# Two attention and expert layers on eight cores: later weights loaded step by step, and TensorE's dummy products taken out

## The diff under test

The fill steps leave TensorE's list; all other steps keep their order and banks. SyncE's requests for later weights wait for steps of TensorE: attn_a's output weights for the fourth scores, the gate weights and the router for the first head's transposes, the V weights of attn_b for the fourth head's, its K and Q weights for the eighth's, and the experts' down weights and attn_b's output weights for the twelfth's. What was one transfer of 1536 KB is three of 512 KB with a semaphore each, and that of 1728 KB is two.

```diff
--- before.py
+++ after.py
@@ -40,37 +40,36 @@
 ORDER = {
     "pe": """
-        fill:31 x_t:0=0 qk:1=1 qk:3=2 fill:6 qk:0=3 qk:2=4 scores:0=5,6 scores:1=7,1 scores:2=3,0 scores:3=4,5 v:1=2
+        x_t:0=0 qk:1=1 qk:3=2 qk:0=3 qk:2=4 scores:0=5,6 scores:1=7,1 scores:2=3,0 scores:3=4,5 v:1=2 v:2=6 qk:4=1
...
@@ -258,7 +257,8 @@
         loaded_x = [sem(f"loaded_x{b}") for b in range(BATCH)]
         loaded_a = [sem(f"loaded_a{j}") for j in range(PIECES)]
         loaded_o = [sem(f"loaded_o{i}") for i in range(2)]
-        loaded_b = sem("loaded_b")
+        loaded_b = [sem(f"loaded_b{w}") for w in range(3)]
+        loaded_d = sem("loaded_d")
         loaded_e = sem("loaded_e")
         stored = sem("stored")
         consts = sem("consts")
@@ -397,6 +397,9 @@
         def load_piece(eng, j):
             eng.dma_start(piece(raw_w, j), piece(attn_a, j)).then_inc(loaded_a[j], 16)
 
+        def load_b(eng, w):
+            eng.dma_start(raw_w[:, w * WIDTH:(w + 1) * WIDTH], attn_b[:, w * WIDTH:(w + 1) * WIDTH]).then_inc(loaded_b[w], 16)
+
         def load_o(eng, layer, weights):
             eng.dma_start(raw_o[layer][:, :, :].rearrange("p j n -> p (j n)"), weights[:, 3 * WIDTH:4 * WIDTH])\
                .then_inc(loaded_o[layer], 16)
@@ -407,15 +410,26 @@
             for j in (4, 5, 3):
                 load_piece(eng, j)
             eng.dma_start(x_flat[:, TILES * P:2 * TILES * P], x_in[1]).then_inc(loaded_x[1], 16)
+
+            eng.wait_ge(scores_made, 4)
             load_o(eng, 0, attn_a)
-            eng.dma_start(raw_e[:, :, :, :].rearrange("p w a n -> p (w a n)"), experts).then_inc(loaded_e, 16)
+            eng.wait_ge(turn_made, 1)
+            gates = 2 * FBLOCKS * P
+            eng.dma_start(raw_e[:, 0:2, :, :].rearrange("p w a n -> p (w a n)"), experts[:, 0:gates]).then_inc(loaded_e, 16)
             eng.dma_start(raw_r[:, :], wr).then_inc(loaded_e, 16)
-            load_o(eng, 1, attn_b)
-
-
+
+
+            eng.wait_ge(turn_made, 4)
             eng.wait_ge(a_lo_done, PIECES)
             eng.wait_ge(qk_made, max(COUNT["qk", n] for n in range(PLAIN)))
-            eng.dma_start(raw_w[:, :], attn_b[:, 0:3 * WIDTH]).then_inc(loaded_b, 16)
+            load_b(eng, 2)
+            eng.wait_ge(turn_made, 8)
+            load_b(eng, 1)
+            load_b(eng, 0)
+            eng.wait_ge(turn_made, 12)
+            eng.dma_start(raw_e[:, 2, :, :].rearrange("p a n -> p (a n)"), experts[:, gates:gates + FBLOCKS * P])\
+               .then_inc(loaded_d, 16)
+            load_o(eng, 1, attn_b)
 
             for b in range(BATCH):
                 eng.wait_ge(added, COUNT["add", STAGES - BATCH + b])
@@ -498,7 +512,7 @@
 
             def second_high(job):
                 w, c = job
-                eng.wait_ge(loaded_b, 16)
+                eng.wait_ge(loaded_b[w], 16)
                 eng.activation(half(w_hi[1], w, c), half(raw_w, w, c), ACT.Copy, scale=SCALE if w == 0 else 1.0)\
                    .then_inc(b_hi_done, 1)
 
@@ -764,6 +778,7 @@
                     eng.wait_ge(weighed, COUNT["weigh", k])
                 else:
                     eng.wait_ge(gated, COUNT["hidden", k])
+                eng.wait_ge(loaded_d, 16)
                 add_to_sum(expert_stage(u), ("down", k), hid[:, k % HID, :], raw_e[:, 2, f, :]).then_inc(down_made, 1)
 
             each_step("pe", {"fill": fill, "x_t": x_t, "v": v, "qk": qk, "scores": scores, "turn": turn, "av": av,
```

More of the change, by code:

```diff
@@ L73 @@
-        down:34 down:35""",
+        x_t:0=0 qk:1=1 qk:3=2 qk:0=3 qk:2=4 scores:0=5,6 scores:1=7,1 scores:2=3,0 scores:3=4,5 v:1=2 v:2=6 qk:4=1
+        qk:5=4 v:3=5 qk:7=2 v:0=6 x_t:1=7 turn:0=0 qk:6=4 turn:3=3 turn:2=0 scores:5=7,1 scores:4=5,4 turn:1=0 v:6=1
+        qk:9=6 turn:5=5 qk:8=4 qk:10=0 turn:4=3 turn:7=7 turn:6=2 av:0=1 scores:6=4,7 scores:7=2,3 scores:8=5,1
+        scores:9=7,6 turn:8=3 turn:11=2 qk:12=0 turn:10=3 av:2=4 av:1=6 av:3=7 turn:13=4 turn:9=5 qk:11=2 out:0=6
+        out:3 out:1 turn:12=5 v:5=7 turn:15=3 out:2 turn:14=0 scores:11=4,1 scores:12=5,2 scores:10=0,7 av:5=4 av:6=3
@@ new lines @@
+        av:7=1 av:4=7 turn:18=3 out:5 turn:16=4 turn:17=0 out:6 out:7 turn:19=7 out:4 turn:22=1 qk:15=5 qk:13=2 v:7=6
+        turn:23=7 qk:14=5 v:4=3 x_t:2=1 turn:20=6 scores:15=2,0 scores:13=7,4 scores:14=1,5 turn:21=3 logits:0=0
+        gate_up:1=6 gate_up:2=2 av:9=5 av:11=7 av:10=4 av:8=0 turn:25=1 gate_up:4=3 gate_up:3=5 turn:24=6 gate_up:5=1
+        gate_up:0=7 gate_up:6=0 gate_up:7=4 turn:27=6 turn:30=7 out:10=5 out:8 turn:26=2 turn:28=1 out:11 out:9
+        turn:29=7 turn:31=2 cw_t:0=6 av:12=3 av:15=2 av:13=6 av:14=7 out:12 spread:5=4 spread:3=3 spread:4=1 out:13
@@ new lines @@
+        out:15 out:14 spread:8=0 gate_up:8=6 spread:2=7 spread:6=2 spread:7=3 down:0=1 down:4 down:5 spread:1=4
+        down:3 down:2 down:1 x_t:3=5 down:6 down:7 down:8 gate_up:9=7 logits:1=2 gate_up:11=4 gate_up:10=3
+        gate_up:14=6 gate_up:13=0 gate_up:15=5 x_t:4=1 gate_up:12=2 gate_up:17=7 cw_t:1=3 gate_up:16=4 spread:10=0
+        qk:17=1 spread:11=3 spread:15=5 spread:13=2 qk:16=0 spread:12=6 qk:18=5 v:8=3 scores:17=2,1 scores:16=7,0
+        scores:18=3,5 qk:20=4 spread:17=1 qk:19=6 down:10=0 down:11 spread:16=1 down:15 down:13 spread:14=7 down:17
@@ new lines @@
+        scores:19=6,4 scores:20=2,7 turn:32=1 qk:21=5 down:14 down:9 down:16 down:12 turn:34=3 turn:35=6 turn:33=2
+        qk:23=1 v:11=0 qk:22=4 turn:37=5 x_t:5=7 v:10=6 scores:21=0,3 scores:22=4,2 turn:36=6 v:9=5 qk:25=7 qk:26=3
+        turn:38=0 qk:24=5 v:15=1 turn:39=4 scores:23=0,6 scores:24=5,2 av:17=7 av:18=3 av:16=7 turn:43=4 turn:41=0
+        qk:27=7 turn:45=3 v:12=1 turn:40=0 turn:44=3 scores:26=6,7 scores:25=0,2 scores:27=4,5 av:20=1 av:19=3
+        turn:42=7 turn:47=6 qk:29=1 qk:28=2 turn:46=7 qk:30=0 v:14=6 v:13=5 turn:50=7 av:23=4 av:21=3 av:22=2
@@ new lines @@
+        scores:28=1,0 scores:29=5,4 turn:54=3 turn:51=2 turn:48=6 out:21=7 qk:31=3 out:16 out:19 turn:49=6 turn:55=1
+        out:23 out:18 out:17 out:22 turn:53=4 out:20 turn:52=6 scores:31=3,5 scores:30=2,0 av:25=1 av:26=4 av:24=7
+        av:27=6 x_t:6=2 turn:57=0 turn:59=4 turn:58=3 turn:60=6 logits:2=2 gate_up:19=5 gate_up:23=4 turn:61=0
+        gate_up:18=2 turn:63=6 turn:62=3 turn:56=0 gate_up:20=7 av:30=1 av:29=6 av:31=0 av:28=3 cw_t:2=5 gate_up:21=2
+        out:24=0 out:30 out:25 out:31 out:27 spread:21=1 spread:19=3 spread:20=5 spread:23=6 out:28 out:26
@@ new lines @@
+        spread:22=7 out:29 gate_up:24=2 gate_up:22=5 gate_up:26=1 gate_up:25=3 down:21=4 spread:26=0 x_t:7=5 down:18
+        spread:25=2 spread:24=6 down:19 logits:3=5 gate_up:27=6 gate_up:28=1 gate_up:30=7 down:20 gate_up:29=3
+        down:24 down:22 gate_up:32=5 gate_up:31=2 cw_t:3=0 down:25 gate_up:33=1 down:26 spread:29=6 spread:31=3
+        down:23 spread:30=7 spread:28=0 spread:33=2 down:27=1 gate_up:35=7 down:30 spread:35=0 gate_up:34=4
+        spread:32=6 spread:34=5 down:31 down:33 down:29 down:32 down:28 down:34 down:35""",
```

## What the kernel has to compute

```python
# x: (16, 256, 128) float32; 16 heads of 64; 16 experts of width 64, top 2, and a shared expert of width 128
x = x + attn_a(layernorm(x), w_q, w_k, w_v, w_o)            # causal softmax attention
x = x + ffn(layernorm(x), Wr, Wg, Wu, Wd, Sg, Su, Sd)
x = x + attn_b(layernorm(x), Wq, Wk, Wv, Wpost)             # full attention, gelu ahead of Wpost, X + P
x = x + ffn(layernorm(x), Wr, Wg, Wu, Wd, Sg, Su, Sd)       # the same expert weights again

def ffn(xf, ...):
    shared = silu(xf @ Sg) * (xf @ Su) @ Sd
    probs = softmax(xf @ Wr); the two largest weigh the experts (cw)
    routed = sum over experts of (silu(xf @ Wg[e]) * (xf @ Wu[e]) @ Wd[e]) * cw[:, e]
    return routed + shared
```

## Baseline

| | |
|---|---|
| median of 2 runs | 214.95 us (214.59 to 215.31) |
| profiled execution, time of its own | 214.0 us |
| span of its slowest core (core 3) | 212.2 us |
| spans of the eight cores | 192.3, 194.7, 211.6, 212.2, 211.7, 211.7, 211.3, 212.0 us |
| PE, DVE, ACT, POOL busy on core 3 | 207.4, 152.9, 134.5, 80.6 us |
| DMA on core 3 | 6.82 MB, nearly all within the first 30 us |

### Its profile

One profiled execution on the slowest core, in us unless ns is written; L12 is line 12 of the kernel. 1 busy time (PEld: TensorE's weight loads), 2 busy tenths in 40 slices (PEclk: granted clock), 3 DMA queues, 4 the chain that ended last, 5 costly groups with the idle time before them and its releaser, 6 DMA issues.

```text
span 212.2 us, 5006 instructions; the slowest of 8 cores (192.3 to 212.2 us)
## 1 busy us (share of the span) xinstructions
PE 207.4 (98%) x1637; PEld 185.1 (87%) x1637; DVE 152.9 (72%) x536; ACT 134.5 (63%) x424; POOL 80.6 (38%) x122
## 2 busy tenths in 40 slices
PE   7999999999999999999999999999999999999995
PEld 7889888887988997999999989697789879799994
DVE  0289667779798584678889787788548867577772
ACT  2489988795889633023798767588969276463320
POOL 5105746649852741101017144907931373001000
PEclk9998888888888888888888888888888889999999
DMA  5995170000000000000000000000000000000000
GB/s 154 231 276 222 34 264 3 2 0 5 0 2 3 0 0 5 0 3 0 0 3 2 5 0 0 3 0 0 3 0 5 2 0 3 0 0 3 2 28 25
DMA packets 2185, 6.82 MB, mean 32 GB/s; under 512 B 368, under 2 KB 880, under 8 KB 1904
## 3 DMA queue, kind: packets, MB, share of 16 engines
q1 hardware_dynamic: 1728, 5.71, 9.2%
q10 hardware_dynamic: 432, 0.79, 1.3%
HBM read 6.23 MB, written 0.26 MB: 31 GB/s over the span
## 4 chain that ended last, share of the span: by engine, by line
PE 88%; issue 7%; POOL 2%; DVE 1%; POOLq 0%; ACT 0%; DVEq 0%
PE bank L706 14%; PE bank L667 13%; PE bank L679 13%; PE bank L693 13%; PE bank L598 9%; PE bank L599 9%; PE bank L600 9%; PE bank L595 3%; PE bank L644 2%; PE bank L758 2%; POOL probs L468 1%; PE bank L620 1%; PE bank L737 0%; POOLq L200 0%; DVE x L880 0%
## 5 line engine op out<-in xcount | busy, mean ns | idle before, releaser
L872 DVE COPY probs_t<-bank 128x384 f32<-128x384 f32 (+1 forms) x64 | 38.4, 616 | 13.2 <-PE bank L679 12.5
L468 POOL TENSOR_TENSOR probs<-probs,rec 128x512 f32<-128x512 f32 x32 | 32.5, 1040 | 40.3 <-DVE rec L865 40.3
L473 POOL TENSOR_TENSOR probs<-probs,rec 128x128 f32<-128x128 f32 x64 | 33.4, 552 | 33.0 <-DVE rec L865 33.0
L679 PE MATMUL bank<-ident,probs 128*128 128x128 f32 x224 | 36.9, 305 | 0.0
L540 ACT ACTIVATE probs<-bank,negmax 128x256 f32<-128x256 f32 x64 | 29.6, 478 | 9.1 <-DVE negmax L850 7.0
L679 PEld LDWEIGHTS bank<-ident,probs 128*128 128x128 f32 x224 | 29.0, 154 | 4.0 <-issue 2.4
L693 PE MATMUL bank<-probs_t,values 128*64 128x256 f32 (+1 forms) x256 | 30.9, 400 | 0.0
L540 ACT ACTIVATE probs<-probs,negmax 128x128 f32<-128x128 f32 x64 | 28.3, 450 | 0.6 <-DVE negmax L858 0.4
L693 PEld LDWEIGHTS bank<-probs_t,values 128*64 128x64 f32 x256 | 18.8, 153 | 10.1 <-issue 1.2
L580 ACT ACTIVATE silu_s<-bank 128x256 f32<-128x256 f32 x31 | 11.6, 384 | 22.9 <-PE bank L600 12.4
L850 DVE TENSOR_REDUCE negmax<-bank 128x2 f32<-128x512 f32 x32 | 20.9, 680 | 4.7 <-PE bank L667 4.7
(11 more groups left out here) (109 smaller groups left out, 469.9 us busy)
## 6 DMA issues: line engine op xcount, KB each, us to landing
raw_e<-in_experts SPq DMA_DIRECT2D x1, 1728.0 KB, 13.9
raw_w<-in_attn_b SPq DMA_DIRECT2D x1, 1536.0 KB, 8.5
raw_w<-in_attn_a ACTq DMA_DIRECT2D x3, 256.0 KB, 5.5
raw_w<-in_attn_a SPq DMA_DIRECT2D x3, 256.0 KB, 6.7
raw_o<-in_attn_a SPq DMA_DIRECT2D x1, 512.0 KB, 11.2
raw_o<-in_attn_b SPq DMA_DIRECT2D x1, 512.0 KB, 14.4
x<-in_x SPq DMA_DIRECT2D x2, 128.0 KB, 6.2
out_x<-x SPq DMA_DIRECT2D x2, 128.0 KB, 1.7
```

The source lines that it names most:

```text
L468: last = eng.tensor_tensor(probs[:, h % PROBS, :, :], probs[:, h % PROBS, :, :], rec[:, h % PROBS, :].unsqueeze(2).to_broadcast([P, TILES, ...
L473: last = eng.tensor_tensor(part, part, rec[:, h % PROBS, t:t + 1].to_broadcast([P, (t + 1) * P]), ALU.mult)
L679: last = eng.transpose(bank_of("turn", h)[:, turned_at(not layer, k, q)], probs[:, h % PROBS, q, k * P:(k + 1) * P], ident[:, :])
L872: eng.tensor_copy(probs_t[:, h % TURNS, 0:cols], bank_of("turn", h)[:, 0:cols]).then_inc(turn_taken, 1)
```

## On the chip

Faster: a run takes 8.4% less time than it did.

| | before | after |
|---|---|---|
| median, us | 214.61 (213.83 to 215.36, 10 executions) | 196.52 (195.97 to 197.92, 11 executions) |
| ratio | | 0.916 (95% interval 0.913 to 0.919) |
| profiled execution, its own time and longest span, us | 214.0, 212.2 | 197.64, 195.5 |
| PE busy in the slowest core, us | 207.4 | 182.1 |

A forecast was written before the change was run, and what follows sets the result against it. The prediction took TensorE to bound the kernel, with six cores at a reduced clock setting the time. Removing the dummies added a net 0.5 to 1 us: 214.95 + 0.5, about 215.5 us, range 211.5 to 218.

The forecast's parts named there:

- Which cores set the time: Whole kernel: TensorE bounds it, and the six cores at a mean clock of about 0.857, ending near 212 us, set the time.
- What causes the fall: Opening: the fall to 0.81 comes during dense real products, which stay; rival: no fall, near 196 us, faster given 0.16.
- Later weights cause no new wait: Weights requested later still arrive before first reads at 33.6 and 41.5 us; the early queue gains up to 1 us.
- What the dummies are worth: Opening: removing the 31 and six dummy products costs net 0.5 to 1 us, less what a later fall gives.
- The loss at the lower clock: First x transposes and QK products: some 4 us at half clock without the dummies, costing about 2 us.
- the 0.1 to 0.4 us ahead of the first transpose: Before the first transpose: time given back because it need not wait for the dummies to end, 0.1 to 0.4 us.
- The clock's later life: After the opening: a later fall to 0.81 would take something off the net cost; no size given.

## Afterwards

### Why the prediction was wrong

The main cause of the measured gain is the granted clock. Before, in every one of 28 executions whose cores were read, at least one pair of cores (0 and 1, 2 and 3, 4 and 5, 6 and 7: the clock always fell on both of a pair) fell to a granted clock of 0.81 in the opening and kept it for most of the kernel (core 3 from about 17 to 176 us), which put the slowest core at 212 us where an undisturbed one ended at 192 us. After the change no pair fell in 12 executions, and all cores end at 191 to 196 us. Both parts of the change are needed for that. With only the dummies put back 7 of 24 pairs fell, with only the early requests put back 19 of 32, with both 95 of 112, with neither 0 of 48.

**Which cores set the time: right.** The prediction said that TensorE bounds the kernel and that the six cores at a mean clock of 0.857 set the end. They did: a fallen and an undisturbed core of the same execution ended 212.2 - 192.3 = 19.9 us apart, and freeing the fallen ones is more than the whole gain of 214.61 - 196.52 = 18.1 us.

**What causes the fall: the step that failed.** The prediction named the mechanism, that without the dummies and transfers the clock might stay up and the kernel end near 196 us, and put it aside (0.16 for faster) because the fall comes during dense real products, which stay. The runs show that these products alone do not bring it: with neither dummies nor early requests 0 of 48 pairs fell. Early requests without dummies brought down 19 of 32 pairs; the same with TensorE held back until they had landed, 0 of 16. The kernel before with TensorE held back in that way fell in 9 of 44 pairs, where it fell in 42 of 52 without. So most of the falls go with the overlap of transfers and first products. Some are left where dummies run and that overlap is gone on each core: these 9 of 44, and 2 of 16 with late requests, dummies and TensorE held back until the first attention layer's weights had landed. With TensorE held back and no dummies there was none in 16.

The profile of before held a hint: two cores ran the same dense products, all of them, at 1.000 or close to it, so those products did not by themselves bring a core down. In that execution the opening of both had been broken up: core 0 stood still for 1.06 us for a piece of weights, and core 1 ran at the lower of the clock's two levels from 10 to 12 us. Their PE timeline and windows:

```profile
9.73 1.10 PE L644 MATMUL bank<-xt_full,raw_w 128*128 128x256 f32 x4 [1.06 <-DMA raw_w<-in_attn_a]
10.00:12.00 2.00, 2.00 (x6) 1.39 (x6) 0.00 (x0) 1.15 (x4) 0.00 (x0) 0.50 1.03 355
```

That this is why they escaped is not shown. But it put the question into the opening, the stretch that the change lightened on both sides, and a chance of 0.16 was too little for it.

The Trainium skill, "TensorE: Matmul & The Clock Gate", in its note on the peak-current limiter (section "Seeing it yourself"), tells of a 13/16 clock taken by a whole die once three of its cores run dense matmuls. The level agrees (0.81 in the windows). That it is to be budgeted for any all-core dense kernel does not hold here: eight cores ran this one at 0.998 to 1.000 in all of 12 executions. Nor does the whole die go: with the early requests alone put back, cores 4 and 5 ended at 194.3 and 193.1 us at a clock of 1.000, cores 6 and 7 of the same die at 0.859 and 0.860.

**Later weights cause no new wait: right.** With the early requests put back alone, an execution without a fall took 196.98 us, the changed kernel 196.52 us: by this one execution the place of the requests is worth nothing by itself. How far they can go was shown by asking for all of them near 28 us: on core 1 ScalarE waited 4.2 us for the gate weights and router, TensorE 3.4 us behind it and then ran at a granted clock of 0.54 to 0.61 for 4 us, and the kernel took 203.1 us.

**What the dummies are worth: mis-sized.** The prediction gave their removal a net cost of 0.5 to 1 us, though its own terms (2 us lost, 0.7 and 0.1 to 0.4 us given back) come to 0.9 to 1.2 us. Executions without a fall took 194.05 us with the dummies and 196.52 us without, so 2.5 us. The loss at the lower clock was put at about 2 us; the sixteen QK products alone took 5.3 to 6.6 us by core after, against 1.99 + 1.89 us, a loss of 1.4 to 2.7 us, and with the x transposes (0.66 against 0.38 us) 1.7 to 3.0 us. And the 0.1 to 0.4 us ahead of the first transpose did not come back: on the median core it starts at 7.04 us against 6.86 us, and on the slowest at 9.03 us, behind a late xn of VectorE. On the median core the first scores begin at 13.9 us against 12.5 us.

**The clock's later life.** Of a fall moved to a later time the prediction made only a small deduction, without a size, and none was seen.

What stays open is why the opening is sensitive and why cores go by pairs. Transfers of about 300 GB/s beside 6 us of dense products, from 30 to 36 us, brought none of 8 pairs down in two executions, so it is not the overlap as such. Held-back starts also change how the cores stand against each other in time, which was not varied by itself. The traces at hand do not make it the deciding thing: the first scores of the eight cores began within 3.6 us of each other before, where six cores fell, and within 1.6 us with only the dummies put back, in an execution where none fell.

### What to carry to other kernels

Read the span and the granted clock core by core before anything else. If some cores run the same program at 1.00 and others at 0.81, the fall is not a given: look at what runs in the stretch where it begins, keep bulk transfers that are not needed yet out of it, and weigh a warm-up of TensorE (2.5 us here) against the risk that it adds (some 19 us whenever a pair of cores falls). The transfers cannot wait for long either: asked for all at once near 28 us they cost 6.6 us here. Judge such a change over many executions and count fallen cores, since a median of the slowest core hides how near the margin a kernel is.

### What the runs showed of the hardware that was not expected

- The fall to 0.81 takes cores 0 and 1, 2 and 3, 4 and 5, or 6 and 7 together, never one of them alone, in the 132 fallen pairs of all runs. The lower of the two levels does come on one core alone: 0.50 on core 1 before, from 10 to 12 us, behind waits of 1.28 and 0.47 us, with core 0 at 1.00.
- In the profiled execution of before the fall, begun in the opening, ended between 174 and 178 us on all six cores, in a kernel of 212 us, although TensorE stayed just as busy after it (core 3, 180 to 190 us: 10.00 us busy at 1.00).
- Whether a pair falls differs from execution to execution of one program: the same kernel with the dummies put back took 194.05 us in two executions and 213.5 to 219.1 us in four. In one of these a pair ended at 217 us with a mean clock of 0.82, and another at 208 us with 0.886.
- The records may show a granted clock of 1.00 while the first products of the kernel go at about half pace (four in 2.07 us on core 5 after, against 1.13 us on core 0 before); on core 1 before the windows did show 0.50 (10 to 12 us).
